# A fused attention and token-choice layer on one core: the routing steps of an image pair placed in four chunks of the main loop in place of two

### Which function is being tuned?

```python
# x: (16, 128, 128, 128) f32;  E = 64 experts, K = 8 tokens for each expert and image
x = x + attention_in_4x4_windows(_ln_c(x))         # 4 heads of 32, projection and bias
t = tokens(x)                                      # (16, 16384, 128)
n = _ln_t(t)
probs = softmax(n @ gate_w.T + gate_b, axis=1)     # over the tokens of an image
vals, idx = top_k(probs.transpose(0, 2, 1), K)     # 8 tokens for each expert of each image
gathered = take(n, idx)                            # normalised rows of those tokens
pooled = einsum('bked,bke->bed', gathered, vals)
h = gelu([pooled, 1] @ weight1);  out = [h, 1] @ weight2
t = t + scatter_add(idx, out * vals)
```

### What was edited?

The pair's steps are placed behind slots of four unrolled chunks in place of two, and the loop runs four chunks of a pair in place of six. Ranking stands two slots later (slot 2), finding the tops one slot behind it; marking is cut into two parts (`mark_tops` in slot 5, `mark_tokens` in slot 8); the gathers are issued in slots 10 to 17; the statistics are taken in two halves of four rows (slots 16 and 18), for which the gathers signal two semaphores, one for each half; the aggregation follows in slot 19 and the coefficients in slot 21; the eight pooling steps are cut into four parts of two, in slots 24 to 27. The work itself stays. After the loop the last pair does the same steps in the old order.

```diff
@@ slots_with_pairs
-                    for c in range(first, first + 2):
+                    for c in range(first, first + 4):
                         for u in range(CH):
                             step(CH * c + 2 * CH + u, u, lambda k: True, c)
                             pair_step(CH * (c - first) + u, g - 1)
-                    first += 2
+                    first += 4
@@ gather
-                .then_inc(gathers_in[b], 16)
+                .then_inc(gathers_in[k // 4], 16)
@@ statistics, coefficients, pooling
-        def stats_of_rows(dve, b):
-            dve.wait_ge(gathers_in[b], K8 * 16)
-            for n in range(K8 * b, K8 * b + K8):
+        def stats_of_rows(dve, b, half):
+            dve.wait_ge(gathers_in[half], 64 * (b + 1))
+            for n in range(K8 * b + 4 * half, K8 * b + 4 * half + 4):
-        def pool_rows(dve, b):
+        def coefs_of_rows(dve, b):
...
+        def pool_rows(dve, b, part):
             dst = pooled[:, C * b:C * b + C]
-            for k in range(K8):
+            for k in range(2 * part, 2 * part + 2):
@@ GpSimd
-                    if 3 <= at < 3 + K8:
-                        gather(pool, b, at - 3)
-                    if at == CH + 6:
+                    if 10 <= at < 10 + K8:
+                        gather(pool, b, at - 10)
+                    if at == 2 * CH + 4:
                         rstd_of_pair(pool, b)
@@ ScalarE
-                    if at == 2:
+                    if at == 5:
                         exp_of_maxima(act, b)
-                    if at == 3:
+                    if at == 6:
                         exp_of_tops(act, b)
@@ VectorE
-                    if at == 0:
+                    if at == 2:
                         rank_chunks(dve, b)
-                    if at == 1:
+                    if at == 3:
                         find_tops(dve, b)
+                    if at == 5:
                         mark_tops(dve, b)
-                    if at == 2:
+                    if at == CH:
+                        mark_tokens(dve, b)
+                    if at == CH + 1:
                         tokens_of_tops(dve, b)
-                    if at == 3:
+                    if at == CH + 2:
                         weigh_chunks(dve, b)
-                    if at == 5:
+                    if at == CH + 3:
                         weigh_tops(dve, b)
-                    if at == CH + 3:
-                        stats_of_rows(dve, b)
-                    if at == CH + 5:
+                    if at == 2 * CH:
+                        stats_of_rows(dve, b, 0)
+                    if at == 2 * CH + 2:
+                        stats_of_rows(dve, b, 1)
+                    if at == 2 * CH + 3:
                         aggregate_stats(dve, b)
-                    if at == CH + 7:
-                        pool_rows(dve, b)
+                    if at == 2 * CH + 5:
+                        coefs_of_rows(dve, b)
+                    if 3 * CH <= at < 3 * CH + 4:
+                        pool_rows(dve, b, at - 3 * CH)
```

More of the change, by code:

```diff
@@ L230, in metaformer_layer @@
         toku_ready = sem("toku_ready")
-        gathers_in = [sem(f"gathers_in{b}") for b in range(PAIRS)]
+        gathers_in = [sem(f"gathers_in{i}") for i in range(2)]
         g_var_ready = sem("g_var_ready")
@@ L359, in mark_tops, with mark_tokens @@
                                    top_f[:, of_pair(b)].unsqueeze(2).to_broadcast([P, K8, 64]), ALU.is_equal))
+        def mark_tokens(dve, b):
             kept(dve)
@@ L413, in pool_rows @@
             keep(dve.tensor_reduce(g_off[:, b:b + 1], g_mean[:, n], X, ALU.add))
-            kept(dve)
+        def pool_rows(dve, b, part):
             dst = pooled[:, C * b:C * b + C]
-            for k in range(K8):
+            for k in range(2 * part, 2 * part + 2):
                 n = K8 * b + k
+                kept(dve)
                 if k == 0:
@@ L425, in pool_rows @@
                     keep(ins)
-                    kept(dve)
-            ins.then_inc(pooled_ready, 1)
+                else:
+                    ins.then_inc(pooled_ready, 1)
         def wait_uses(eng, s, n, u, k, ring, per, more=0):
@@ L1134, in _ @@
                 select(0)
-                stats_of_rows(dve, b)
+                for half in range(2):
+                    stats_of_rows(dve, b, half)
                 aggregate_stats(dve, b)
-                pool_rows(dve, b)
+                coefs_of_rows(dve, b)
+                for part in range(4):
+                    pool_rows(dve, b, part)
                 for b in range(1, PAIRS):
```

### What did one profiled run look like?

The page is one execution under the profiler, slowest core; times in us unless marked ns, Lnnn a source line. Parts: engine busy times, 40 slices in busy tenths (PEclk is TensorE's granted clock), DMA queues, the critical chain, the costliest instruction groups (busy, mean ns, idle before and its releaser), DMA issues. The chain is left out here.

```text
span 3928.7 us, 155295 instructions
## 1 busy us (share of the span) xinstructions
PE 3695.3 (94%) x52686; PEld 2845.5 (72%) x52686; DVE 3393.9 (86%) x11800; ACT 3389.0 (86%) x7065; POOL 3072.2 (78%) x3753
## 2 busy tenths in 40 slices
PE   8999999999999999999999999999999999999571
PEld 5777777777777777777777777777777777777351
DVE  7888889988998889889898889988898898998661
ACT  7999988999899989999888898999898998899320
POOL 6888878888888878888887788888787887888406
PEclk9999999999999999999999999999999999999785
DMA  4555555555555545555555555555555555556451
GB/s 134 155 152 152 152 146 144 151 151 155 142 146 153 155 140 152 148 155 151 143 150 142 148 147 142 147 152 155 142 149 148 153 153 142 146 152 186 155 202 48
DMA packets 372586, 583.06 MB, mean 148 GB/s; under 512 B 89136, under 2 KB 91760, under 8 KB 372400
## 3 DMA queue, kind: packets, MB, share of 16 engines
q1 hardware_dynamic: 367024, 572.44, 51.3%
q0 software_dynamic: 4096, 8.32, 0.8%
q10 hardware_dynamic: 1280, 0.53, 0.1%
HBM read 173.05 MB, written 138.94 MB: 79 GB/s over the span
## 5 line engine op out<-in xcount | busy, mean ns | idle before, releaser
L558 POOL TENSOR_SCALAR tn<-arena_a,rstd,nmr 128x128 f32<-128x128 f32 x2048 | 898.9, 453 | 432.9 <-DVE nmr L873 414.4
L743 ACT ACTIVATE arena_b<-arena_d,nmr,rstd 128x128 f32<-128x128 f32 x2048 | 845.2, 489 | 173.6 <-DVE nmr L873 170.1
L582 POOL TENSOR_TENSOR rstd<-vareps,minus_half 128x8 f32<-128x8 f32 (+1 forms) x521 | 849.5, 1631 | 12.2 <-DVE vareps L904 12.1
L570 POOL TENSOR_TENSOR arena_a<-arena_d,bp_sb 128x512 f32<-128x512 f32 x512 | 654.8, 1279 | 63.2 <-POOL tn L558 8.4
L589 POOL TENSOR_TENSOR arena_c<-arena_c,rc 128x512 f32<-128x512 f32 x512 | 541.8, 1058 | 170.3 <-DVE rc L958 170.3
L694 PE MATMUL bank<-wp_sb,oT 128*128 128x128 f32 x4096 | 554.5, 279 | 57.8 <-ACT oT L752 57.0
L850 DVE TENSOR_TENSOR arena_a<-bank,arena_a 128x512 f32<-128x512 f32 x512 | 349.3, 682 | 272.3 <-PE bank L694 271.3
L660 PE MATMUL bank<-arena_b,w_sb 128*128 128x512 f32 x1024 | 577.1, 645 | 1.0 <-ACT arena_b L762 1.0
L653 PE MATMUL bank<-arena_b,arena_c 128*32 128x128 f32 x16384 | 547.3, 274 | 8.2 <-DMA arena_b<-arena_c 7.8
L694 PEld LDWEIGHTS bank<-wp_sb,oT 128*128 128x128 f32 x4096 | 507.4, 195 | 63.7 <-ACT oT L752 63.7
L639 PE MATMUL bank<-arena_a,arena_b 128*32 128x128 f32 x16384 | 551.1, 276 | 2.2 <-ACT bank L766 2.2
(11 more groups left out here) (137 smaller groups left out, 6834.5 us busy)
## 6 DMA issues: line engine op xcount, KB each, us to landing
arena_d<-in_x SPq DMA_DIRECT2D x512, 256.0 KB
arena_a<-arena_b SPq DMA_DIRECT2D x2048, 64.0 KB
arena_b<-arena_c SPq DMA_DIRECT2D x2048, 64.0 KB, 2.0
out<-arena_a SPq DMA_DIRECT2D x512, 256.0 KB, 3.0
arena_a<-in_L_ffn_weight SPq DMA_DIRECT2D x40, 256.0 KB, 7.4
arena_b<-in_L_ffn_weight SPq DMA_DIRECT2D x40, 256.0 KB, 5.6
w1h<-in_L_ffn_weight SPq DMA_DIRECT2D x24, 256.0 KB, 4.2
w2h<-in_L_ffn_weight SPq DMA_DIRECT2D x24, 256.0 KB, 4.6
```

The costliest lines, as they stand in the source:

```text
L558: ins = pool.tensor_scalar(tn[k][:, C * j:C * j + C], t[:, C * j:C * j + C], rstd[i][:, 4 + j:5 + j], nmr[i][:, 4 + j:5 + j], ALU.mult, AL ...
L570: pool.tensor_tensor(b, xin[(u - XT) % 4].rearrange("p (j c) -> p j c", j=J), bp_sb[:, :].unsqueeze(1).to_broadcast([P, J, C]), ALU.add)\
L582: pool.tensor_tensor(rstd[i][:, lo:hi], vareps[i][:, lo:hi], minus_half[:, lo:hi], ALU.pow)\
L743: ins = nc.scalar.activation(xn[i][:, C * j:C * j + C], xin[(u - XN) % 4][:, C * j:C * j + C], ACT.Identity, bias=nmr[i][:, j:j + 1], scal ...
```

### How fast was the old version?

| what | number |
|---|---|
| time, median of 3 | 3923.59 us |
| profiled execution: its own time / span in the trace | 3930.42 us / 3928.7 us |
| busy over the span: PE, DVE, ACT, POOL | 94%, 86%, 86%, 78% |
| page, slices of the span: granted clock | 9 tenths or more until the last three slices |
| 685 to 742 us (loop of chunks, no pair step): busy of 57 us: PE, DVE, ACT, POOL | 57.00, 50.86, 54.29, 47.09 us |
| MAX8 (L944), FIND_INDEX8 (L931), once per chunk each | 2272 ns, 2280 ns |
| 514 to 685 us: DVE idle before L339 (`rank_chunks`), until the DMA of `cand` | 6.9 us, once |
| the same over the span | 58.1 us, 8 times |
| 514 to 685 us: PE idle before L694, until ACT's `oT` | 7.1 us, 3 times, longest 4.0 |
| L339 starts in the first three pairs | 550.7, 1006.2, 1461.8 us |
| L315, one gather on POOL (median); issue to landing | 1061 ns; 2.7 us |
| L391, 8 statistics of a pair's gathered rows, each | 267 ns |

### Did it help?

Run time went down by 2.2%.

The kernel takes 3836.87 us after the change (median of three runs, 3836.46 to 3838.62) against 3923.59 us before: a ratio of 0.9776, with a 95% interval of 0.9759 to 0.9794. That is 86.7 us less. The profiled execution of before was 7 us longer than its median, so the two spans, 3928.7 and 3834.9 us, stand 93.8 us apart.

What follows compares the result with a forecast made beforehand. TensorE was taken to bound the loop at 6.89 us a slot. Removing 7 pairs x 14.4 us = 101 us at most, about nine tenths expected, gave 3923.6 - 91 = 3832 us, with 3808 to 3872 us 8 times in 10.

Steps and rivals of the forecast that it cites:

- nine tenths of 7 pairs x 14.4 us: Stretch with a pair's steps: 23 slots at 0.63 us over the steady pace; 101 us at most, about nine tenths expected.
- the two stalls: In each pair's steps, the DVE's candidate wait and one-piece pooling dry TensorE out; together 14.4 us a pair, removed by the change.
- the DVE's wait for the candidates' DMA: Behind slot 0: DVE idle 6.9 us, TensorE runs dry, clock falls to 0.66 for 5 us; should vanish two slots later.
- the pooling in one piece: Just behind FIND_INDEX8: holds the DVE 3.3 us, TensorE runs dry, clock 0.53; in parts adds about 0.9 us to a slot.
- the candidate moves: In slot 0: four moves still take SyncE's time, one reason for expecting only about nine tenths of the gain.
- the third chunk's statistics: Close ahead of MAX8: about 1.1 us added to a slot, another reason for only about nine tenths.
- The way to a slower kernel: Steps in each of four chunks dry TensorE out, roughly 6 us each: 24 us a pair, about 3991 us; slower 0.05.

### Why was the prediction right?

The kernel became 86.7 us faster, 3836.9 us; 3832 us was forecast, 91 us less or nine tenths of 7 pairs x 14.4 us, with 3808 to 3872 us as the range. The direction and the mechanism hold, but the sum came out near partly by luck: it gave the two stalls 20 us too much and left out some 16 us that came from elsewhere.

- **Main cause: the two stalls of a pair's steps.** The prediction said that the DVE's wait for the candidates' DMA and the pooling in one piece dry TensorE out, and that the change removes both. With ranking put back behind slot 0 and the pooling in one piece behind slot 23, all else as in the new kernel, the time was only 16.1 us below before, so the two stalls carry 70.6 of the 86.7 us. TensorE's wait for `oT` (ScalarE's output, which the projection's matmuls read) went from 57.0 us over the span to 1.6 us.
- **Ranking two slots later is the larger part.** With the ranking alone put back, 42.7 us were lost (6.1 us in each of 7 pairs), and the DVE waited for the candidates again, 58.5 us over 8 pairs. From the other side, putting it back where the pooling was already in one piece lost 64.3 - 16.1 = 48.2 us.
- **Pooling in parts is 22 to 28 us, and less through the cut than through the place.** With all pooling in one piece behind slot 23, the last of the third chunk, 22.4 us were lost; with the same piece behind slot 25 only 6.1 us. Slot 23 comes right behind FIND_INDEX8 and a chunk with statistics, where the DVE is late already (busy 10.00 of 10 us from 690 to 700 us, ahead of the piece at 707 us); two slots on, nearly all of the 4.2 us of DVE work could be taken without a loss. The prediction noticed the place but argued from the length.
- **The mis-sized step: "about nine tenths of 14.4 us a pair".** 14.4 us was the whole loss of a pair's stretch against the steady pace, and the prediction put all of it down to the two stalls. The two together gave 70.6 / 7 = 10.1 us, seven tenths. The period of a pair, from one ranking to the next, fell by 455.3 - 443.4 = 11.9 us (without the one long period told below). A pair has 64 slots, so 443.4 - 64 x 6.892 = 2.3 us a pair are left over the steady pace. The prediction had named two remainders, the candidate moves, which take SyncE's time in slot 0, and the third chunk's statistics. The chunk of slot 0 takes 55.2 us against 55.1 us at the steady pace, so the moves cost little there; the second takes 56.1 us, the third 56.9 us, and the fourth, with the pooling, makes up 0.7 us. In windows of the kernel after (DVE the third figure behind the window's length) the DVE is busy for 56.83 of 57 us in the third chunk, the first line, against 50.80 us where no pair step runs, the second line; but no run took the statistics away, so the remainder's cause is not shown.

```profile
651.00:708.00 57.00, 56.19 (x808) 42.47 (x801) 56.83 (x197) 51.69 (x110) 50.68 (x61) 1.00 0.54 152
...
742.00:799.00 57.00, 57.00 (x869) 44.45 (x861) 50.80 (x184) 53.09 (x111) 46.03 (x58) 1.00 0.55 153
```

- **The missing term: one loop with long turns.** The prediction gave the unrolling no term. Unrolling four chunks with every step in its old slot gave 10.1 us (ratio 0.997, 0.9958 to 0.9983). Before, in one of eight loops the DVE had stood still for 4 us at each of five turns, with 26 packets on the instruction queue where the loop ahead of it shows 3. In the trace of before it lies in a wait of the DVE called "issue" (for no semaphore): 31.9 us over the span, 40 times, longest 4.1, of which 19.9 us are that loop's five turns. This term made up for half of the overestimate above: 91 - 71 = 20 us too much from the stalls, 10 us not counted, and about 6 us that fall to the smaller pieces (marking and statistics cut in two, steps further apart), which the runs don't separate from nothing.
- **The way to a slower kernel didn't come.** Steps in four chunks might have made the DVE late once a chunk. It is late in none by enough: the longest of TensorE's waits for `oT` over the span is 0.2 us.

The long turns agree with what the Trainium skill says in Runtime: NRT & Kernel Launch, section "Instruction fetch mechanics": a taken branch whose target lies outside the instruction pages at hand makes the engine wait for a fetch by DMA. The instruction queue's packets in that one loop (26 against 3) agree with it, and the traces here show 4 us a turn; why this loop and not the others isn't shown.

### What carries over to other kernels?

When an engine has slack on average but the bound engine still runs dry, look in windows of a few microseconds at what the engine does in the slots around the stall: a wait that is asked for a slot too early cost 6 us a pair here, and the same 4.2 us of work cost 3.2 us just behind a long instruction and 0.9 us two slots on. Move first, cut second. And before a difference of a per cent is put down to an edit, compare the "issue" waits and the instruction queue's packets of the two traces, loop by loop, since moving code alone can be worth nearly as much as the edit (70.5 us here, against 86.7 us).

### What did the runs show of the hardware that was not expected?

- Forty memsets ahead of the loops, into a new tile that nothing reads, made the kernel 70.5 us (1.8%) slower: the DVE's waits called "issue" ahead of a slot's first statistics rose from 31.9 to 104.6 us, in turns of loops of up to 4.3 us. Which loops have long turns changed with it.
- With the pooling alone put back in one piece, TensorE stalled for about 2 us in each of seven pairs; the granted clock behind it fell in four (0.66 to 0.72 in the lowest window of 5 us) and stayed at 1.00 in three, so the price of such a stall isn't the same each time, and what decides it isn't shown. Behind the stalls of about 4 us at the ranking it fell in all 28 (seven pairs in each of four kernels: 0.50 to 0.83 in the lowest window of 5 us).
- The pooling's scalar_tensor_tensor steps took 435 ns each on average in one chain of seven (24.4 us for 56) and 317 ns in pairs (17.7 us for 56; these counts include the last pair, whose steps stay in one chain). In the two runs with one piece at other slots they took 436 and 447 ns, so it goes with the cut and not with the place: cutting the chain also made its steps cheaper.
